# Issuing the attention's score products of two neighbouring steps together, every second step

## The edit

The products of steps s and s+1 are issued together at every even s, ahead of the side work of both steps. All instructions and waits stay; only TensorE's order changes.

```diff
             def attn_body(b, u, body, output, ahead, project2):
+                def steps(s):
+                    for x in (s, s + 1):
+                        for n in range(2):
+                            if ahead:
+                                score(b + 1, 1 - u, x, n)
+                            scoreT(b, u, x, n)
+
                 for s in range(16):
-                    for n in range(2):
-                        if ahead:
-                            score(b + 1, 1 - u, s, n)
-                        scoreT(b, u, s, n)
+                    if s % 2 == 0:
+                        steps(s)
                     if output and s in (1, 2):
                         weigh(b - 1, 1 - u, 3, s - 1)
```

## The computation

```python
# b=16, n=256, dim=128, 16 heads of 8
qkv = x @ qkv_w.T + qkv_b
q, k, v = (reshaped to b, heads, n, 8)
attn = softmax(einsum('bhqd,bhkd->bhqk', q, k) * SCALE)
out = einsum('bhqk,bhkd->bhqd', attn, v)
return out(b, n, dim) @ out_w.T + out_b
```

## The kernel as it stood

| | before |
|---|---|
| time, median of 3 (lowest, highest) | 920.91 us (919.53, 921.92) |
| the profiled execution: time, span | 918.19 us, 916.5 us |
| busy: TensorE, VectorE, ScalarE, GpSimd | 74%, 73%, 57%, 52% |
| chain that ended last, by engine | PE 58%, DVE 18%, POOL 9%, issue 8%, ACT 4% |
| attention, about | 358 to 618 us |

### Profiler output for the unedited kernel

One profiled execution on the slowest core, in us unless ns is written; L12 is line 12 of the kernel. 1 busy time (PEld: TensorE's weight loads), 2 busy tenths in 40 slices (PEclk: granted clock), 3 DMA queues, 4 the chain that ended last, 5 costly groups with the idle time before them and its releaser, 6 DMA issues.

```text
span 916.5 us, 23822 instructions
## 1 busy us (share of the span) xinstructions
PE 679.4 (74%) x7840; PEld 490.3 (53%) x7841; DVE 669.2 (73%) x1374; ACT 520.3 (57%) x1212; POOL 474.3 (52%) x459
## 2 busy tenths in 40 slices
PE   1365299699999248899899899992897999995000
PEld 1233299588889223344344444431796988895000
DVE  7899968577776348899899899967794877772222
ACT  3365454366665134888888888873642766662000
POOL 3975306678881778482430300002256878735775
PEclk9999589899999666999999999996797999998555
DMA  6230110133334111010000000000201223341223
GB/s 182 73 88 0 56 38 1 47 88 86 87 83 58 50 46 35 10 34 17 0 0 0 0 0 0 2 1 23 71 2 27 84 83 89 86 69 49 75 77 86
DMA packets 55995, 43.65 MB, mean 48 GB/s; under 512 B 8228, under 2 KB 50120, under 8 KB 55944
## 3 DMA queue, kind: packets, MB, share of 16 engines
q1 hardware_dynamic: 46856, 24.35, 9.2%
q0 software_dynamic: 9088, 18.63, 8.8%
HBM read 26.44 MB, written 16.52 MB: 47 GB/s over the span
## 4 chain that ended last, share of the span: by engine, by line
PE 58%; DVE 18%; POOL 9%; issue 8%; ACT 4%; DMA 2%; DVEq 1%; SPq 0%; POOLq 0%; ACTq 0%
PE ps L659 31%; PE ps L770 11%; POOL gy L608 8%; PE ps L966 6%; DVE xn L1352 5%; PE ps L785 4%; DVE mx L1656 2%; PE ps L824 2%; PE ps L979 2%; DVE hl L1359 1%; PE ps L676 1%; DVE rnorm L1380 1%; DMA xres<-in_L_attn_a_x 1%; DVE stats L1326 1%; POOL scratch L594 1%
## 5 line engine op out<-in xcount | busy, mean ns | idle before, releaser
L594 POOL DMA_INDIRECT scratch<-rows,tok_i x156 | 182.6, 1170 | 53.6 <-issue 43.9
L1136 ACT ACTIVATE h<-ps,b1T 128x256 f32<-128x256 f32 x440 | 171.8, 479 | 60.9 <-PE ps L659 60.9
L1656 DVE TENSOR_REDUCE mx<-ps 128x2 f32<-128x512 f32 x256 | 171.3, 687 | 20.3 <-PE ps L659 18.8
L1240 ACT ACTIVATE scratch<-ps 128x512 f32<-128x512 f32 x256 | 148.1, 602 | 36.4 <-PE ps L659 35.4
L608 POOL DMA_INDIRECT gy<-ysorted,slot_i x128 | 121.9, 952 | 75.2 <-DMA ysorted<-yst 37.2
L659 PE MATMUL ps<-xg,w1s 128*128 128x256 f16 x936 | 118.6, 278 | 10.1 <-issue 9.0
L770 PE MATMUL ps<-w2s,hhi 128*128 x1248 | 117.3, 219 | 0.0
L659 PEld LDWEIGHTS ps<-xg,w1s 128*128 x936 | 88.9, 100 | 24.7 <-issue 14.0
L659 PE MATMUL ps<-kst,qst 32*128 32x256 f16 x512 | 92.7, 285 | 9.4 <-DVE mx L1656 9.0
L1505 DVE SCALAR_TENSOR_TENSOR hlo<-h,hhi 128x1024 f16<-128x1024 f32 x78 | 95.6, 1226 | 2.7
L1162 ACT ACTIVATE xg<-ps 128x512 f16<-128x512 f16 x78 | 46.6, 597 | 88.5 <-PE ps L824 88.5
(11 more groups left out here) (215 smaller groups left out, 1343.1 us busy)
## 6 DMA issues: line engine op xcount, KB each, us to landing
ysorted<-yst SPq DMA_DIRECT2D x78, 128.0 KB, 1.9
h<-in_L_ffn_ew SPq DMA_DIRECT2D x16, 256.0 KB, 3.1
rows<-hl SPq DMA_DIRECT2D x8, 512.0 KB, 3.4
scratch<-rows,tok_i POOLq DMA_INDIRECT x156, 2.8
xres<-in_L_attn_a_x SPq DMA_DIRECT2D x4, 512.0 KB, 5.8
gy<-ysorted,slot_i POOLq DMA_INDIRECT x128, 2.5
out_x<-xres SPq DMA_DIRECT2D x4, 512.0 KB, 3.3
b2s<-in_L_ffn_eb SPq DMA_DIRECT2D x1, 512.0 KB, 5.2
```

Source lines behind the costliest of these rows:

```text
L594: pool.indirect_dma_start(grow[:, BT * (f % 4) + t, :], None, rows_dram[r], bass.IndirectOffsetOnAxis(ap=tok_i[:, n:n + 1], axis=0))\
L1136: last = act.activation(h32[:, u % 2, f], HB[u % 2][:, f], ACT.Gelu_apprx_tanh, bias=b1T[:, ds(e * CH + c, 1)], scale=1.0 / PS)
L1240: act.activation(prb[:, (s // 4 * 4 + (s + 2) % 4) % 8, :], ps[:, s % 2, :], ACT.Exp, scale=HD ** -0.5 / (PS * PS))\
L1656: dve.tensor_reduce(mx[:, c, j:j + 5:4], ps[:, 2 + s % 2, :].rearrange("p (n k) -> p n k", n=2), AX_X, ALU.max).then_inc(Att.mx, 1)
```

## Forecast, written ahead of the run

The prediction took the attention as bound by TensorE (busy 19.8 of 20 us), with VectorE at 92% having to follow. Gains and delays summed to about +0.55 us a batch over 15 batches, +8 us: 929 us, range 913 to 940.

## Timing with the edit

The kernel now needs 3.5% more time.

| | before | changed |
|---|---|---|
| median of 8 (lowest, highest) | 920.74 us (918.47, 922.25) | 952.68 us (949.62, 955.29) |
| ratio, 95% interval | | 1.0347 (1.0327 to 1.0366) |
| profiled execution: time, span | 918.19, 916.5 us | 959.68, 957.9 us |
| a batch of the attention at full clock | 16.02 us | 17.53 us |

The change makes the kernel 3.5% slower. The engines' work is the same; it takes longer. This is the head of the changed kernel's page: the span, the busy time of each engine, and the granted clock in 40 slices.

A forecast was written before the change was run, and what follows sets the result against it.

The forecast's parts named there:

- 2/3: Attention, steps 2 and 3: the prediction names no cost here, only six new pairs saving up to 1.9 us a batch.
- 4/5: Attention, steps 4 and 5: QK projection and its halves come 0.35 us later, parts of that swallowed.
- 12/13: Attention, steps 12/13: Q0 comes behind scores 13, the scores of step 14 come 0.5 us later; no 0.31 us gain.
- The gain: Attention, TensorE: each joined pair saves 0.31 us, six new pairs up to 1.9 us a batch; VectorE must follow.
- The way to a faster kernel that the prediction weighed: Attention: VectorE's queue evens out over two steps, batch falls from 16 to about 15.3 us, 910 us; chance of faster 0.20.
- the sum: Attention: all terms together, about +0.55 us a batch over 15 batches that have scores ahead, +8 us, giving 929 us.

## Looking back

### Why the prediction was right in its direction and wrong in its size

The prediction said 929 us, 913 to 940, slower most likely; it is 952.7 us against 920.7.

**Main cause.** Side work of TensorE that ScalarE and VectorE wait for was put behind score products that themselves wait for those engines. Three pairs of steps do this (2/3 stands for the products of steps 2 and 3 issued together, and so on). Each lengthens the batch, and behind TensorE's longer idle stretches its granted clock fell to half. The costliest place is 2/3: with that pair alone put apart, the changed kernel's ratio falls from 1.0347 to 1.0176, half of the loss, and with it alone put together the kernel before goes from 922.4 to 944.6 us. Next are 4/5 (some 11 us of the loss gone when put apart; alone 928.0 us, where before took 919.5) and 12/13 (alone 930.7 us, before 919.5). The other three new pairs together measured 1.0000 (0.9971 to 1.0030).

The steps of the prediction, one by one; "full-clock batch" is one of the attention's 16 batches that ran at the full granted clock throughout.

- *The gain: joined quartets save up to 1.9 us of TensorE a batch, but VectorE must follow.* Right that it would not reach the end. With only the three pairs joined that lose nothing (8/9, 10/11, 14/15), the full-clock batch went from 16.02 to 15.98 us. TensorE was busy 19.8 of 20 us before, and a shorter stream on it ended hardly anything earlier. The way to a faster kernel that the prediction weighed put VectorE's share of a batch at 15.3 us; VectorE's 18.51 busy us of 20 make it 14.8. The Trainium skill, "TensorE: Matmul & The Clock Gate", Part 3 on packing small matmuls, has small matmuls on distinct row groups run at the same time in one array; the trace agrees, with the same twelve matmuls in 0.88 us together and 1.19 apart.
- *12/13: the stack of step 12 (Q0) behind the scores of step 13, +0.5 us a batch.* Right: this pair alone gives +0.47 at full clock, and the scores of step 13 wait 0.40 us for the maximum of step 11, as in the changed kernel. The kernel takes 11 us more with this pair alone joined.
- *4/5: the QK projection 0.35 us later, partly swallowed.* This step failed. The estimate looked at the wait of `score` (the product for the row maxima) for VectorE's maximum and left out the wait of `scoreT` (the product for the exponentials) for ScalarE's exponential. The projection came 1.46 us later (2.11 against 0.65 us behind the matmuls ahead of these scores), and with this pair alone joined a full-clock batch took 0.87 us more. With only `scoreT` of step 5 moved behind the projection in the changed kernel, the batch fell from 17.53 to 16.67 us, all of this share; the projection was then 0.34 us later than before. This is the 0.35 of the prediction, and it cost nothing.
- *2/3 was not in the sum.* This is the step that failed most: the term was put at nothing, without a reason. The sum rested on an ordinary batch and multiplied it by 15. In an ordinary batch 2/3 alone costs 0.29 us, and 0.44 with the other pairs joined. In three batches VectorE has 1.65 us of statistics ahead of the maximum of step 1; the scores of step 3 wait 1.69 us for it, and the weighing and the turn of rows, which before ran in that time, wait with them. Undoing 2/3 in those three batches alone takes the ratio from 1.0347 to 1.0227.
- *The clock was not in the sum.* The changed kernel lost 12.6 us in batches 2 to 13 beyond its full-clock rate. The windows of the whole attention, before, changed, and changed with 2/3 alone put apart, with the granted clock third from the end:

```profile
355.00:619.00 264.00, 249.63 (x2866) 111.91 (x2866) 232.91 (x525) 221.14 (x440) 71.58 (x80) 0.97 0.02 7
```
```profile
360.00:660.00 300.00, 268.11 (x2866) 119.01 (x2866) 232.01 (x525) 225.52 (x440) 72.29 (x81) 0.90 0.02 6
```
```profile
359.00:636.00 277.00, 252.12 (x2866) 114.36 (x2866) 230.71 (x524) 225.16 (x440) 71.25 (x80) 0.97 0.03 7
```
  With 2/3 apart the clock is that of before, and the kernel still takes 14.9 us more: about half of the loss is longer waits at an unchanged clock. The other half comes in with 2/3, and the low clock with it. The windows around the statistics of batch 9, before and changed:

```profile
510.00:514.00 4.00, 1.78 (x22) 0.81 (x24) 3.90 (x18) 3.50 (x5) 0.00 (x0) 1.00 0.00 0
514.00:518.00 4.00, 4.00 (x38) 1.80 (x34) 2.96 (x7) 3.86 (x9) 1.41 (x2) 0.63 0.00 0
```
```profile
540.00:544.00 4.00, 2.27 (x24) 1.03 (x23) 3.93 (x18) 1.14 (x3) 0.00 (x0) 1.00 0.00 0
544.00:548.00 4.00, 3.18 (x22) 1.50 (x26) 3.04 (x7) 3.84 (x6) 0.20 (x1) 0.62 0.00 0
548.00:552.00 4.00, 3.78 (x32) 1.23 (x24) 2.03 (x4) 3.73 (x9) 4.00 (x6) 0.50 0.00 0
552.00:556.00 4.00, 4.00 (x39) 1.91 (x36) 2.22 (x7) 1.77 (x3) 2.04 (x3) 0.60 0.00 0
```
  Before, TensorE idles about 2 us, its clock falls for some 3 us, and it is busy again. Changed, it idles, goes on in pieces (ScalarE came late to its table loads and TensorE waits for its exponential), and the clock is at half from about 545 to 555 us. The two levels are the 1.2 and 2.4 GHz that the Trainium skill, "TensorE: Matmul & The Clock Gate", section "What's actually happening", gives; the trace agrees, with 0.50 and 1.00.

The costs do not add up as single numbers: 22.2 (2/3), 11.2 (12/13) and 8.5 us (4/5) alone make 41.9, the whole 31.9. Full-clock batches nearly add (0.29 + 0.87 + 0.47 = 1.63, measured 1.51). The clock does not add: its mean over the profiled execution is 0.853 with 2/3 alone, below the whole change's 0.863, so 2/3 alone drew more half-clock time than with the others. Why is open. How much of the 12.6 us is the clock itself and how much the waits that come with it was not separated by a run.

### What to carry to other kernels

On an engine that takes its work in order, moving an instruction ahead moves all of its waits ahead of what it passes: list every semaphore of the moved instruction, and ask who waits for the work it overtakes. Do so for the odd iterations too (here three of sixteen, with an extra block on another engine), since they held about a third of the loss. A pair is worth joining only where its second half is ready by then; and the busy share of 99% on TensorE did not mean that a faster TensorE ends earlier.

### What the runs showed of the hardware that was not expected

- With only the products of steps 2 and 3 put together, the granted clock stood at 0.50 from about 376 to 400 us while TensorE's busy time was 4.00 of 4 us in every window from 378 us on but one; it ran 24 to 31 matmuls in 4 us, against 48 to 50 in undisturbed windows of the kernel before. Before, the clock did not fall at all behind the same statistics of batch 1 (granted clock 1.00 from 372 to 400 us) nor behind those of batch 5; behind those of batch 9 it was back after some 3 us.
- The clock fell behind shorter waits as well: the changed kernel's batches 4, 7 and 12 took 18.84, 18.89 and 18.83 us, the others without statistics near them 17.53, and in each of the three the clock fell at the end of a TensorE wait of 0.97 to 0.98 us for the exponential of step 3, ahead of the projection at 4/5 (the projection is 1.46 us long in them, in a batch at full clock 0.83; the row is of batch 7). The same wait does not always bring it: the changed kernel's batch with the projection at 568.01 us has the 0.98 us wait too and stays at full clock. With 4/5 or 2/3 put apart, and also with 2/3 apart in three batches only, the profiled executions have no such fall away from the statistics.
```profile
507.88 1.46 PE L659 MATMUL ps<-xT,wbT 128*128 x6
```
- ScalarE's change of table for the square root and back costs two loads of 1.28 us in each of the three batches with statistics, in which it can't take an exponential. The rows of the changed kernel:
```profile
L1192 ACT ACT_TABLE_LOAD x3 | 3.8, 1283 | 0.1
L1245 ACT ACT_TABLE_LOAD x3 | 3.8, 1283 | 0.1
```
